# A pairwise-interaction kernel with Strassen products: row order, load times and the ring of all transfers changed

## The diff under test

The rows of a pass come in another order. Before it was 5, 6, 1, 3 pairs in pass 0 and 5, 6, 3, 1 in pass 1 (sources 1, 0, 3, 2 and 1, 0, 2, 3); now it is 5, 1, 3, 6 and 5, 3, 6, 1 (sources 1, 3, 2, 0 and 1, 2, 0, 3). Source 3 of pass 0 is also the first second field, so it is in SBUF from the start. The order, the places and the turns of the field loads, and the turns in which sources are rounded and summed, follow. The last row now comes behind a row with Strassen pairs, so the last turn finishes one: its products 3 and 4 are put among the last plain pieces. The later loads of weights and fields move from ScalarE's ring to SyncE's, behind the stores of a turn. Only the first two weight loads stay on ScalarE's ring. The fields per place and the number and size of the transfers are otherwise the same: 17 field loads of 1 MB in both lists.

```diff
--- before.py
+++ after.py
@@ -52,12 +52,12 @@
 PLAIN_TURN = (False, 2)
 ROW_PLANS = (
     (0, 1, (3, 8, 6, 4, 7), (PLAIN_TURN, PLAIN_TURN, (True, 1), (True, 1))),
-    (0, 0, (3, 8, 4, 6, 7, 5), ((True, 1), (True, 1), (True, 1), (True, 1))),
     (0, 3, (4,), (PLAIN_TURN,)),
     (0, 2, (3, 8, 4), (PLAIN_TURN, PLAIN_TURN, PLAIN_TURN)),
+    (0, 0, (3, 8, 4, 6, 7, 5), ((True, 1), (True, 1), (True, 1), (True, 1))),
     (1, 1, (3, 8, 4, 6, 7), ((True, 1), (True, 1), (True, 2))),
+    (1, 2, (3, 8, 4), (PLAIN_TURN, PLAIN_TURN, PLAIN_TURN)),
     (1, 0, (3, 8, 4, 6, 7, 5), ((True, 1), (True, 1), (True, 1), (True, 1))),
-    (1, 2, (3, 8, 4), (PLAIN_TURN, PLAIN_TURN, PLAIN_TURN)),
     (1, 3, (4,), (PLAIN_TURN,)),
 )
 ROWS = len(ROW_PLANS)
@@ -71,10 +71,10 @@
 
 
 FIELD_LOADS = (
-    (0, 3, 1, None), (0, 8, 2, None), (0, 0, 3, None), (0, 4, 4, None), (0, 6, 5, None),
-    (0, 7, 6, 1), (0, 5, 0, 4), (0, 2, 3, 5), (1, 1, 7, 6),
-    (1, 3, 6, 8), (1, 8, 5, 8), (1, 0, 3, 9), (1, 4, 0, 9), (1, 6, 1, 10), (1, 7, 2, 11),
-    (1, 5, 4, 13), (1, 2, 7, 15),
+    (0, 3, 1, None), (0, 8, 2, None), (0, 6, 3, None), (0, 4, 4, None), (0, 7, 5, None),
+    (0, 2, 6, 1), (0, 0, 0, 3), (1, 1, 6, 6), (0, 5, 7, 7), (1, 3, 0, 8),
+    (1, 8, 1, 10), (1, 4, 2, 10), (1, 6, 4, 11), (1, 2, 5, 12), (1, 7, 3, 12),
+    (1, 0, 6, 13), (1, 5, 7, 16),
 )
 PLACES = 8
 LEAD_WEIGHTS = 4
@@ -213,8 +213,8 @@
 
 
 
-ROUND_LEFT = {0: 2, 1: 3, 2: 0, 3: 1, 4: 2, 5: 3, 6: 1}
-SUM_LEFT = {0: (1, 0), 3: (1, 1), 4: (1, 0)}
+ROUND_LEFT = {0: 1, 1: 0, 2: 1, 3: 3, 4: 1, 5: 1, 6: 2}
+SUM_LEFT = {2: (1, 1), 3: (1, 1), 5: (1, 1)}
 
 
 def rounds_next(turn):
@@ -429,8 +429,27 @@
                 if n < OWN_PAIRS:
                     sp.dma_start(raw[:, n], wt[:, n]).then_inc(raw_landed[n], 16)
 
+            def wait_place(load):
+
+                old = EVICTED.get(load)
+                if old is None:
+                    return
+                for row in range(ROWS):
+                    if (PASS_OF[row], SOURCE_OF[row]) == old:
+                        sp.wait_ge(x_lo_ready, TILES * (row + 1))
+                        if row in TROWS:
+                            for k in range(4):
+                                sp.wait_ge(t_summed[k], TROWS.index(row) + 1)
+                plains = [u.n for u in PLAIN if (PASS_OF[u.row], u.j) == old]
+                if plains:
+                    sp.wait_ge(multiplied, CHUNKS * (max(plains) + 1))
+                strassens = [u.n for u in STRASSEN if (PASS_OF[u.row], u.j) == old]
+                if strassens:
+                    sp.wait_ge(s_multiplied, 4 * (max(strassens) + 1))
+
             def load_field(load):
                 part, role = load
+                wait_place(load)
                 sp.dma_start(field(part, role), x_cols[:, part, role]).then_inc(landed[PLACE[load]], 16)
 
             def store_plain(half):
@@ -464,6 +483,7 @@
             for n, load in enumerate(HEAD_LOADS[1:]):
                 load_weights(2 + n)
                 load_field(load)
+            weights = 1 + len(HEAD_LOADS)
             for turn in TURNS:
                 a, b = turn.a, turn.b
                 if turn.prior and turn.prior.halves:
@@ -471,11 +491,16 @@
                 early = len(turn.halves) <= 1
                 if early and b:
                     store_c1(b, turn.prior.h_c1)
+                while weights < min(WEIGHTS_UNTIL[turn.n], OWN_PAIRS):
+                    load_weights(weights)
+                    weights += 1
                 if not early:
                     if turn is not TURNS[-1]:
                         store_plain(turn.halves[0])
                     if b:
                         store_c1(b, turn.prior.h_c1)
+                for load in LOADS.get(turn.n, ()):
+                    load_field(load)
                 if b:
                     store_c2(b, turn.h)
             for k, (half, piece) in enumerate(LAST_PIECES):
@@ -538,10 +563,15 @@
 
             def last_plain(turn):
 
-                pe.wait_ge(s_multiplied, 4 * len(STRASSEN))
-                if turn.k == 0:
-                    pe.wait_ge(x_lo_ready, TILES * (turn.row + 1))
+                b = turn.b
+                product_3(b)
+                pe.wait_ge(x_lo_ready, TILES * (turn.row + 1))
+                pe.wait_ge(s_multiplied, 4 * (len(STRASSEN) - 1))
                 for k, (half, piece) in enumerate(LAST_PIECES):
+                    if k == 1:
+                        product_4(b)
+                    if k == len(LAST_PIECES) - 1:
+                        pe.wait_ge(s_multiplied, 4 * len(STRASSEN))
                     pe.wait_ge(w_lo_ready, half.count + 1)
                     pe.wait_ge(multiplied, half.before.count + 1)
                     for c in range(CHUNKS):
@@ -763,30 +793,6 @@
                 nc.scalar.copy(x_split[:, 0, HI, c, tile(t)], first(0)[:, c, tile(t)]
                                ).then_inc(first_hi_ready if c == 0 else x_hi_ready, 1)
 
-            def wait_place(load):
-
-                old = EVICTED.get(load)
-                if old is None:
-                    return
-                for row in range(ROWS):
-                    if (PASS_OF[row], SOURCE_OF[row]) == old:
-                        act.wait_ge(x_lo_ready, TILES * (row + 1))
-                        if row in TROWS:
-                            for k in range(4):
-                                act.wait_ge(t_summed[k], TROWS.index(row) + 1)
-                plains = [u.n for u in PLAIN if (PASS_OF[u.row], u.j) == old]
-                if plains:
-                    act.wait_ge(multiplied, CHUNKS * (max(plains) + 1))
-                strassens = [u.n for u in STRASSEN if (PASS_OF[u.row], u.j) == old]
-                if strassens:
-                    act.wait_ge(s_multiplied, 4 * (max(strassens) + 1))
-
-            def load_field(load):
-                part, role = load
-                wait_place(load)
-                act.dma_start(field(part, role), x_cols[:, part, role]).then_inc(landed[PLACE[load]], 16)
-
-            weights = 1 + len(HEAD_LOADS)
             for n in range(2):
                 act.dma_start(raw[:, n], wt[:, n]).then_inc(raw_landed[n], 16)
             act.wait_ge(zeroed, 1)
@@ -809,11 +815,6 @@
                     round_row(turn.row + 1, 1)
                 if turn.prior and turn.prior.halves:
                     add_plain_bias(turn.prior.halves[-1])
-                while weights < WEIGHTS_UNTIL[turn.n]:
-                    act.dma_start(raw[:, weights], wt[:, weights]).then_inc(raw_landed[weights], 16)
-                    weights += 1
-                for load in LOADS.get(turn.n, ()):
-                    load_field(load)
                 if splits_next(turn) and b:
                     round_row(turn.row + 1, 0)
                     round_row(turn.row + 1, 1)
@@ -852,8 +853,9 @@
                         round_row(turn.row + 1, 0)
                     if a is None and not splits_next(turn):
                         round_row(turn.row + 1, 1)
-                if not early and turn is not TURNS[-1]:
-                    add_plain_bias(turn.halves[0])
+                if not early:
+                    if turn is not TURNS[-1]:
+                        add_plain_bias(turn.halves[0])
                     if b:
                         add_c1_bias(b, turn.prior.h_c1)
                 if b:
```

## The program it belongs to

```python
def _L0_rec_ref(emb_inputs, weight, bias):     # emb (2048, 16, 256), weight (120, 256, 256), bias (120, 256), float32
    row_idx, col_idx = np.triu_indices(NUM_FIELDS, k=1)
    p = emb_inputs[:, row_idx]
    q = emb_inputs[:, col_idx]
    out = jnp.einsum('bpe,pef->bpf', p, weight) * q + bias
    return out                                  # (2048, 120, 256)
```

## Baseline

| | before |
|---|---|
| time, median of 3 | 194.17 us |
| time of the profiled execution | 194.22 us |
| its span, slowest core | 192.7 us (other cores 191.0 to 192.3) |
| mean granted TensorE clock, this core | 0.963 |
| busy PE / DVE / ACT / POOL | 168.8 / 135.1 / 133.8 / 97.0 us |
| moved on this core | 54.49 MB, mean 283 GB/s |
| ring of SyncE (q1) / ring of ScalarE (q10) | 38.82 MB, 58.0% / 15.47 MB, 26.2% of 16 engines' span |

### Its profile

One profiled execution on the slowest core, in us unless ns is written; L12 is line 12 of the kernel. 1 busy time (PEld: TensorE's weight loads), 2 busy tenths in 40 slices (PEclk: granted clock), 3 DMA queues, 4 the chain that ended last, 5 costly groups with the idle time before them and its releaser, 6 DMA issues.

```text
span 192.7 us, 3252 instructions; the slowest of 8 cores (191.0 to 192.7 us)
## 1 busy us (share of the span) xinstructions
PE 168.8 (88%) x698; PEld 133.1 (69%) x698; DVE 135.1 (70%) x166; ACT 133.8 (69%) x224; POOL 97.0 (50%) x155
## 2 busy tenths in 40 slices
PE   6597837978979999999998998999719999998992
PEld 4375616766868888868865877887517888886882
DVE  1276706699997875685996899998724885859253
ACT  3435378259999786777767977399196687497463
POOL 0115617838668764213296998845618354224110
PEclk9999995899999999999999999999966999999999
DMA  4999999994999999999999999999964555556546
GB/s 68 270 265 321 333 360 321 374 339 173 209 267 316 316 290 418 234 293 338 322 334 325 327 337 374 386 327 286 378 278 165 218 218 218 219 214 244 202 175 260
DMA packets 14563, 54.49 MB, mean 283 GB/s; under 512 B 1744, under 2 KB 2000, under 8 KB 12496
## 3 DMA queue, kind: packets, MB, share of 16 engines
q1 hardware_dynamic: 11232, 38.82, 58.0%
q10 hardware_dynamic: 3312, 15.47, 26.2%
HBM read 22.82 MB, written 31.46 MB: 282 GB/s over the span
## 4 chain that ended last, share of the span: by engine, by line
PE 42%; DMA 20%; issue 11%; DVE 10%; ACT 8%; SPq 4%; POOL 2%; ACTq 1%; DVEq 0%; POOLq 0%
DMA fields<-xt 20%; PE parts L557 18%; PE sums L533 14%; PE parts L533 7%; DVE staged L1008 2%; ACT staged L750 2%; DVE t_raw L971 2%; DVE staged L1012 2%; DVE x_split L958 1%; PE parts L549 1%; ACT x_split L720 1%; SPq L430 1%; SPq L452 1%; DVE t_split L964 1%; SPq L434 1%
## 5 line engine op out<-in xcount | busy, mean ns | idle before, releaser
L533 PE MATMUL sums<-x_split,w_plain 128*128 128x512 f32 x264 | 67.4, 398 | 0.3 <-DVE staged L1008 0.3
L533 PEld LDWEIGHTS sums<-x_split,w_plain 128*128 128x128 f32 x264 | 50.9, 193 | 11.7 <-issue 0.7
L557 PE MATMUL parts<-t_split,w_strassen 128*128 128x512 f32 x156 | 45.0, 410 | 13.0 <-ACT parts L736 10.2
L873 POOL TENSOR_TENSOR w_plain<-raw,w_plain 128x256 fp32r<-128x256 f32 x34 | 28.9, 849 | 50.2 <-ACT w_plain L679 50.1
L750 ACT ACTIVATE staged<-staged,biases 128x1024 f32<-128x1024 f32 x32 | 36.7, 1151 | 19.4 <-DVE staged L1008 19.4
L557 PEld LDWEIGHTS parts<-t_split,w_strassen 128*128 128x128 f32 x156 | 29.5, 195 | 23.2 <-issue 17.7
L1012 DVE TENSOR_TENSOR staged<-parts,fields 128x512 f32<-128x512 f32 x52 | 34.6, 684 | 3.5 <-DMA fields<-xt 1.6
L1008 DVE TENSOR_TENSOR staged<-sums,fields 128x1024 f32<-128x1024 f32 x23 | 28.0, 1219 | 10.2 <-PE sums L533 10.0
L557 PE MATMUL parts<-x_split,w_strassen 128*128 128x512 f32 x117 | 31.8, 396 | 0.5 <-DVE staged L1008 0.5
L557 PEld LDWEIGHTS parts<-x_split,w_strassen 128*128 128x128 f32 x117 | 22.2, 191 | 5.8 <-issue 1.2
L533 PE MATMUL parts<-x_split,w_plain 128*128 128x512 f32 x96 | 23.4, 392 | 2.6 <-DVE staged L1008 1.2
(11 more groups left out here) (42 smaller groups left out, 170.6 us busy)
## 6 DMA issues: line engine op xcount, KB each, us to landing
out<-staged SPq DMA_DIRECT2D x58, 512.0 KB, 12.4
fields<-xt ACTq DMA_DIRECT2D x12, 1024.0 KB, 13.5
fields<-xt SPq DMA_DIRECT2D x4, 1024.0 KB, 20.5
raw<-wt ACTq DMA_DIRECT2D x11, 256.0 KB, 7.8
fields<-xt SPq DMA_DIRECT2D x4, 256.0 KB, 7.8
fields<-xt SPq DMA_DIRECT2D x2, 512.0 KB, 9.6
raw<-wt SPq DMA_DIRECT2D x4, 256.0 KB, 16.6
out<-staged SPq DMA_DIRECT2D x3, 256.0 KB, 2.7
```

Of the source, the lines that this page charges most:

```text
L533: mm = pe.matmul(bank, w_plain[:, w, m, PLAIN_BLOCK[m][c]], x_split[:, turn.row % 2, x, c, tile(t)], start=(c == 0 and w == HI and x == HI ...
L557: mm = pe.matmul(parts[:, bank], w_strassen[:, w, weights], samples(x), start=(opens and w == HI and x == HI), stop=(closes and w == LO), ...
L873: nc.gpsimd.tensor_tensor(w_plain[:, LO, half.m], raw_of(half.unit)[:, half.m::2], w_plain[:, HI, half.m].bitcast(F32), ALU.subtract).then ...
```

## Timing with the edit

The edit cost 1.8% of the run time.

| | before | after |
|---|---|---|
| time, median | 194.35 us (4 runs) | 198.12 us (4 runs) |
| ratio to the kernel before, 95% interval | | 1.018 (1.011 to 1.025) |
| time of the profiled execution | 194.22 us | 198.51 us |
| its spans, all cores | 191.0 to 192.7 us | 186.2 to 197.0 us |
| granted TensorE clock, slowest core | 0.963 | 0.949 |

What follows compares the result with a forecast made beforehand. With the matmuls unchanged, only TensorE's 24 us of idleness and its lowered clock could change. The sum was 194.2 - 6.4 (hole) - 2.5 (start) + 2.5 (new waits) = 187.8 us, 183 to 194.5 in 8 of 10 cases.

Steps and rivals of the forecast that it cites:

- The hole at 138 us: At 138 to 144 us, source 2 of pass 1 loaded and rounded in turn 15: 4.8 us idle and 1.6 us clock vanish.
- The start: From 14 to 38 us, 6 us idle at clock 0.86: perhaps 2.5 us come back as source 0 leaves the queue's head.
- New waits from the one ring: Pass 1 bunches six loads into turns 10 to 13 behind stores; source 2 may hold ScalarE in turn 13: 2.5 us charged.
- The DMA engines don't forbid a shorter time: Over the whole span: the rings were busy for 84% of it, 162 us, so a shorter time stays possible.
- The last turn's extra work: In the last turn: the extra VectorE work was put at nothing.
- The strongest way to the other side: In pass 1, one ring makes bunched loads late; two holes of 5 us replace one, about 197 us; slower got 0.10.

## Looking back

### Why the prediction was wrong

Main cause: the changed kernel is slower because its field and weight loads stand in one ring behind the stores. With the loads put back on ScalarE's ring near the top of a turn, rows and load turns as changed, it took 183.9 us, 0.941 of the kernel before, against 198.1 us and 1.018 with everything in SyncE's ring. Where in the turn they are issued is the smaller part: with the field loads on ScalarE's ring but as late in the turn as SyncE issues them (the weights at the top of it) it was still 0.946, and in the one ring but at the top of the turn only 0.991. The new rows and load turns are a gain of about 6%; the one ring takes it all and about 2% more. In the kernel before, the same move of the loads alone cost 2.8%. There the source behind the longest hole was late by its issue, 10.2 us later than before (some 4 us of them a lag that TensorE already had), and not by its time in the ring, 7.1 us against 10.6: on SyncE a load stands behind the stores twice, in the ring and in SyncE's own order, behind its waits for the results to be stored.

The steps of the prediction, one by one:

- **The hole at 138 us would go, worth 6.4 us.** The mechanism was right. It came from a source loaded and rounded in the same turn, and with two rings and the new load turns TensorE has no such hole, and its clock stays up behind the start. But in the kernel as changed the same source (source 2 of pass 1, now loaded in turn 12 and rounded in turn 13) still came late: issued at 108.0 us, landed at 122.4 us, ScalarE waiting 7.2 us for it, TensorE idle for 6.1 us. The hole moved; it didn't go. With the field loads on ScalarE's ring at the same late point of the turn ScalarE still waited 4.3 us for it and TensorE 2.8 us, so here the late issue weighs more than the ring.
- **The start would give back 2.5 us.** Right in kind, too small. At 38 us TensorE was 29 matmuls ahead of the kernel before, which is 6.6 us at 0.227 us each. With the loads put back on ScalarE's ring it was 17, or 3.9 us: the rest of the better start came with the one ring, from which only losses were expected.
- **New waits from the one ring, charged with 2.5 us.** This is the step that failed: that source 2 could land late and hold ScalarE was seen, its size was not. Two holes, of 6.7 and 6.1 us idle and 2.0 and 2.3 us of lowered clock behind them, cost 17 us. The charge was taken from the 13.5 us that a field load took on ScalarE's own ring, where it need not stand behind stores. The profile before had the better row: 256 KB of weights took 16.6 us on SyncE's ring, behind the head loads, and 7.8 us on ScalarE's (rows below). The same 256 KB took 16.1 us in the changed kernel. That row is of the first loads of the kernel, which stood behind other loads and not behind stores, so it is a hint and no price. Field loads issued at almost the same moments, 57, 64 and 67 us, took 19.2, 19.0 and 19.7 us in the one ring and 15.2, 14.3 and 16.4 us on their own.
- **Only source 2 of pass 1 was looked at.** The larger hole came from source 1 of pass 1, issued at 57.3 us in turn 6 and rounded in turn 8, though it is first used in turn 12. ScalarE works in order, so a rounding that comes too soon holds up everything behind it. With that rounding a turn later the first hole vanished, but TensorE's next wait was 9.8 us and the time only 1.007 of the kernel before: the second source took 18.1 us in the ring, where it had taken 14.4.
- **The DMA engines don't forbid a shorter time.** Right, and it is why the rings' load was no warning. The packets took 165.9 us in the changed kernel and 166.6 us in the one of 183.9 us with two rings. The work was the same, the waiting was dealt out otherwise: with two rings a store took 16.8 us at the median and a load of weights 9.9 us, in the one ring 8.8 and 16.1 us. The stores' 8.8 us is not a property of the one ring: with the loads at the top of the turn it was 14.8 us in one ring too. A store was hardly waited for (3.9 us of VectorE in the kernel with two rings), a load by ScalarE, VectorE and GpSimd.
- **The last turn's extra work costs nothing.** A small miss. From the last bias to the end of the span it is 4.5 us (192.5 to 197.0) where it was 2.4 (190.3 to 192.7), and the stores of a Strassen pair now stand ahead of those of the last pieces. With two rings it is 3.8 us. That is 1 to 2 us which the sum left out; no run changed the last turn alone.
- **The strongest way to the other side** was named as two holes of 5 us from loads stuck behind stores, 197 us, and is what happened, at 198.1 us. A loss of over 2% got a chance of 0.10; the measured 1.8% lies just inside the band of within 2%, which got 0.24, and above the range of 183 to 194.5 us. No row spoke against two holes, and one row of the page, the weights on either ring, hinted at them.

The two rows of the page before (KB each, median us from issue to landing):

```profile
raw<-wt ACTq DMA_DIRECT2D x11, 256.0 KB, 7.8
...
raw<-wt SPq DMA_DIRECT2D x4, 256.0 KB, 16.6
```

On the chip, by the rows: loads issued at almost the same moment land 3.3 to 4.7 us later in the one ring, and a load issued 3.8 us sooner in the one ring (at the top of the turn) landed only 2.3 us sooner. The Trainium skill, DMA: Bandwidth & Descriptors, section "Queues, rings and completion order", says that a DMA engine consumes one ring in ring order and goes round between the rings that have work. The runs agree: with a ring of their own the loads pass the stores and land sooner, and a store took 16.8 us at the median against 14.8 us in one ring, both with the loads at the top of the turn.

The same page of the Trainium skill, section "Issuing engines are not separate DMA queues", says that starting transfers from several engines only saves the time that the issue takes on them. For the amount moved the traces agree (165.9 and 166.6 us of packet time). For the time of the kernel they don't: in the same order of rows, with the loads at the top of a turn, it is 0.941 of the kernel before with two rings and 0.991 with one. The measurement decides.

What stays open: no run had the weights on one ring and the fields on the other, so their shares are not parted. The gain of about 6% is that of the new rows, load turns and last turn together; no run parts them. The point of issue matters in the one ring (0.991 at the top of the turn, 1.018 late); whether that is SyncE's wait for biased results or the stores that get ahead in the ring was not parted either; in the kernel before with only the loads moved, the trace shows the wait.

### What to carry to other kernels

Before loads are moved to another ring, read the time from issue to landing of a small transfer on that ring in the profile: it is the queue that each load will stand in. Read too what the issuing engine waits for before it comes to the load. Keep loads with a deadline off the ring that carries the stores, when hardly anything waits for the stores; here the DMA engines were just as busy and the kernel 5 to 8% faster. And for each load, find the first instruction that waits for it on an engine that works in order, not the first use of its result: moving one such wait here only uncovered the next.

### What the runs showed of the hardware that was not expected

A ring's backlog is large beside its transfers: with the DMA engines full, 256 KB took 16.1 us in the shared ring and 9.9 us in the ring without stores, and in the shared ring a 1 MB field took no longer (16.2 us). And a long idle stretch of TensorE is paid for a second time: behind 6.7 us of idleness the granted clock was 0.67 over the next 6.8 us (its two levels are 1.2 and 2.4 GHz, so a mix of both), and 21 matmuls were done in time for 30. Of the 14 us between the kernels with one ring and with two, some 4 us (2.0 and 2.3 us behind the two holes) are this clock.
